# A graph layer with top-k experts: the root's place among the gathers, the order of the first loads, and an early split of two experts' weights

## The chip, the cores and the metric

The kernel runs on one core of a Trainium2 chip. The metric is device time in microseconds of one execution; lower is better. The core's engines are TensorE (PE; its weight loads are PEld), VectorE (DVE), ScalarE (ACT), GpSimd (POOL) and SyncE (SP), each with an instruction queue of its own that runs in order. SP issues the plain DMAs, POOL the indirect ones (gathers and scatter-adds). Engines wait for each other and for DMAs by semaphores.

## The reference

There are 8192 tokens of 256 channels. With an integer adjacency matrix of 8192 x 8192 (a nonzero entry has a chance of 0.000244, so a row has two neighbours on average):

```python
xn = layernorm(x)
keep = (adj > 0) & (cumsum(adj > 0, axis=1) <= 64)
cnt = keep.sum(axis=1)
nb_mean = (keep @ xn) / max(cnt, 1)
xi = leaky_relu(xn @ W_line.T + b_line)
xj = leaky_relu(nb_mean @ W_nb.T + b_nb)
x = x + xi + where(cnt > 0, xj, 0)

xf = layernorm(x)
probs = softmax(xf @ gate_w.T + adaptive_bias)          # 64 experts
topw, topi = top_k(probs, 8); topw = topw / (sum(topw) + 1e-8)
# each expert takes its first 512 tokens in order
y[e] = (silu(buf[e] @ w1[e]) * (buf[e] @ w3[e])) @ w2[e]  # 256 -> 512 -> 256
out = x + sum over a token's kept pairs of topw * y + (silu(xf @ ws1) * (xf @ ws3)) @ ws2
```

All inputs are fp32 or int32.

## The kernel before, in words

The work has three stages: a layer normalisation, a loop over 64 tiles of 128 tokens, and a loop over 64 experts. Every engine's program is written out by hand; `run_steps` (L31) writes the first steps and the last ones out one by one (the token loop's steps 0 to 15 and 56 to 68, in blocks of eight) and the rest as a hardware loop of eight steps a round. In step i an engine does, for several tiles at once, the part of the work that is due: `valid(lag)` tells whether tile i - lag exists, and `i.back(lag)` is that tile.

**Normalisation** (SP L368 to L396, VectorE L830 to L869, ScalarE L635 to L642). Eight chunks of x, 1 MB each, are loaded, normalised and stored to `xn_d` in DRAM. The normalised chunks stand in the second half of the adjacency buffer `adj_sb`, whose two halves hold two adjacency tiles (4 MB each, 128 x 8192 int32, loaded in four parts). Adjacency tile 0 is issued behind the fourth store (L396). Behind the last store SP issues the weights of the token stage (L397 to L403: w_line and w_nb of 256 KB, the gate of 64 KB, ws1, ws3 and ws2 of 512 KB, six biases), then two stores of zeros into spare rows of `rows_d` and `out` (L405 to L408, 640 and 512 KB), waits for all normalised rows to be stored (L409), and issues adjacency tile 1, rows of tile 0, and adjacency tile 2 (L411 to L426). Adjacency tile i waits for the sign of tile i - 2, as it takes that tile's buffer (L383).

**The token loop.** For tile i:
- ScalarE, `sign` (L654): the sign of the adjacency entries as bf16, with a sum by row, the count of neighbours. It needs the tile's DMA and, for its buffer, `sign_free` of tile i - 2.
- VectorE, `find` (L885): a few small instructions on the counts and a search (L899) that gives the positions of a row's first eight nonzero entries. Where a row has more than eight, `find_more` (L935) strikes those out and searches again.
- POOL, `step` (L557): eight indirect gathers of rows of `xn_d` (L529). After the third of them stands `second_root` (L535) for tile i - 3: it waits for the variance of that tile (`mv_done`, L1011 on VectorE), adds a constant (L538) and raises to the power -0.5 (L543).
- ScalarE, `mean_diag` (L687, the identity scaled by 1/count) and `zero_near` (L649, clears the gather buffer of the next tile).
- TensorE: transposes of the tile's own rows (L1246), sums of the gathered rows by products with `mean_diag` (L1252), and the projections (L1271, L1274), of which L1271 adds the biases.
- VectorE, `graph_layer_and_route` (L968): the leaky relu, the residual (L980, L991), mean and variance (L1001, L1011), and for the tile before it the routing weights (L996 to L1020). Then the gate of the shared expert (`gate_hidden`, L1032), the base addition of an older tile (`add_shared`, L1047), and as the last of the step `row_shift` (L1024), which waits for POOL's root and makes the shift of the second normalisation (L1029). The search of the next tile comes behind it.
- ScalarE makes the normalised row from the shift (L696), TensorE transposes it (L1198) and goes on to scores, shared expert and ranks; ScalarE's sign of a later tile comes at the step's head.
- SP stores ranks, rows and the base (L435 to L451).

The biases enter the products as pairs: ScalarE rounds them (L643 to L646, ahead of its first sign, behind a wait for all weights), VectorE makes three small instructions of them (L871 to L878, ahead of its first search), and TensorE waits for both at its head (L1173 to L1176).

**The expert loop.** After the last tile ScalarE stores the totals of the ranks (L730), SP loads the ranks of an expert (L462), VectorE compares them (L1074), TensorE picks rows (L1288), and VectorE makes the ids of the expert's 512 slots (`make_ids`, L1086, last at L1101). POOL gathers the slots' rows from `rows_d` in four gathers (L603). TensorE transposes them (L1341); ScalarE rounds them to a high part (L768) and VectorE takes the low part (L1149, by the helper at L1114). Weights come in two buffers, `w13_sb` (w1 and w3, 512 KB each) and `w2_sb`; SP loads them when the buffer's last split is done (L479 to L488), ScalarE rounds them (`round_w13`, L757; for experts 0 and 1 at L781 to L783), and VectorE makes the low part, two instructions an expert (L1151 to L1154). Each hidden product (L1310) is three matmuls of high and low parts (L1306 to L1308); the first of an expert waits for both splits (L1316). The weight tiles take the memory of the token stage's tiles, `adj_sb` first.

The order around the root, in the kernel:

```python
for k in range(NBR):                                        # L578
    gather(near[:, i.slot(4), k, :], idx[i.slot(4)][:, k:k + 1], near_in[i.slot(4)][k // 4])
    if k == 2 and valid(3):
        second_root(i.back(3))
```

and in `row_shift` (L1026):

```python
dve.wait_ge(root_done, t.n + 1)
...
dve.scalar_tensor_tensor(out=shift[:, :], in0=mv[:, 0:1], scalar=-1.0, in1=rstd[:, :],
                         op0=ALU.mult, op1=ALU.mult).then_inc(shift_done, 1)
```

## Time and profile before

| what | value |
|---|---|
| median of 3 runs | 2430.06 us (2428.66 to 2432.71) |
| the profiled execution's own time | 2429.64 us |
| its span | 2427.9 us |
| TensorE busy | 2072.5 us (85%) |
| VectorE busy | 1792.2 us (74%) |
| ScalarE busy | 1499.6 us (62%) |
| POOL busy | 1351.5 us (56%) |
| bytes moved by DMA | 523.27 MB, mean 216 GB/s |

The profile is one execution. A timeline gives for each instruction its start in us from the span's start, its duration, engine, line, operation, what it writes and reads, and in brackets how long the engine had been idle and what ended that. Instructions of one engine overlap a little where nothing holds them. The token loop's searches run from 77.7 to 1167 us, the first expert product starts at 1244.57 us.

### The profile page before, as it was taken

The numbers are of one execution on the slowest core, as the hardware profiler recorded it, in microseconds if no ns is written. First come the engines' busy times: TensorE is split into PE (matmuls) and PEld (weight loads), VectorE is DVE, ScalarE is ACT, GpSimd is POOL, SyncE is SP. The second block draws the span as 40 slices with busy tenths as digits, with TensorE's granted clock in tenths as the row PEclk, the third lists the DMA queues.
The fourth block names the chain that finished last, engine by engine and source line by source line (L and its number), as shares of the span: only waits on it lengthen the run. The fifth ranks groups of instructions, "written<-read, shape, count | busy, mean of one in ns | idle before, by whom it ended". The sixth has DMA issues, their size and how long they took to land.

```text
span 2427.9 us, 39596 instructions
## 1 busy us (share of the span) xinstructions
PE 2072.5 (85%) x11841; PEld 1685.3 (69%) x11841; DVE 1792.2 (74%) x3458; ACT 1499.6 (62%) x1989; POOL 1351.5 (56%) x1195
## 2 busy tenths in 40 slices
PE   0289669895798398999969999999999999999997
PEld 0266446663566266666648888888888888888886
DVE  5699969897698598999556666766766766666763
ACT  5788468784586387888335555555555555555553
POOL 0366466554465365555326676766655655665664
PEclk9999879997798698999979999999999999999998
DMA  8999659795598297987146666666666666666663
GB/s 344 402 356 338 245 208 345 289 349 197 197 344 307 99 342 301 347 326 279 38 159 152 154 155 162 158 148 159 156 145 161 156 143 161 147 154 161 157 145 35
DMA packets 239553, 523.27 MB, mean 216 GB/s; under 512 B 56230, under 2 KB 158055, under 8 KB 204508
## 3 DMA queue, kind: packets, MB, share of 16 engines
q1 hardware_dynamic: 162060, 428.09, 47.8%
q0 software_dynamic: 77184, 92.56, 20.6%
q8 instruction: 88, 1.44, 0.3%
q14 instruction: 141, 1.16, 0.1%
q10 hardware_dynamic: 80, 0.02, 0.0%
HBM read 510.74 MB, written 63.06 MB: 236 GB/s over the span
## 4 chain that ended last, share of the span: by engine, by line
PE 53%; DVE 21%; issue 10%; POOL 8%; DMA 3%; ACT 2%; POOLq 1%; SPq 1%; DVEq 0%; ACTq 0%
DVE idx L899 16%; PE bank L1306 15%; PE bank L1307 15%; PE bank L1308 15%; POOL near L529 6%; PE bank L1341 2%; PE bank L1234 2%; ACT sign_sb L658 1%; DMA adj_sb<-in_adj 1%; POOL rstd L543 1%; DVE idx_more L928 1%; DVE sign_sb L921 1%; PE bank L1252 1%; DMA near<-xn_d,idx_more 1%; PE bank L1274 1%
## 5 line engine op out<-in xcount | busy, mean ns | idle before, releaser
L529 POOL DMA_INDIRECT near<-xn_d,idx x512 | 526.4, 1028 | 475.6 <-issue 247.6
L899 DVE FIND_INDEX8 idx<-ones,sign_sb 128x8 uint32<-128x8200 bf16 x64 | 556.4, 8694 | 0.0
L658 ACT ACTIVATE sign_sb<-adj_sb,minus_half 128x8192 bf16<-128x8192 int32 x64 | 455.3, 7115 | 111.8 <-DVEq L948 104.9
L603 POOL DMA_INDIRECT gathered<-rows_d,slot_ids x256 | 297.1, 1161 | 378.1 <-DVE slot_ids L1101 243.6
L623 POOL DMA_INDIRECT out<-y_sb,add_ids x256 | 434.7, 1698 | 107.3 <-issue 85.9
L739 ACT ACTIVATE silu<-bank 128x512 f32<-128x512 f32 x256 | 151.8, 593 | 453.4 <-PE bank L1308 453.4
L1306 PE MATMUL bank<-slots_high,w_high 128*128 128x512 f32 x1024 | 407.2, 398 | 11.6 <-issue 9.7
L1308 PE MATMUL bank<-slots_high,w_low 128*128 128x512 f32 x1024 | 400.6, 391 | 0.0
L1307 PE MATMUL bank<-slots_low,w_high 128*128 128x512 f32 x1024 | 400.1, 391 | 0.0
L1120 DVE TENSOR_TENSOR eh_sb<-silu,bank 128x512 f32<-128x512 f32 x256 | 175.4, 685 | 269.4 <-ACT silu L739 269.4
L1114 DVE TENSOR_TENSOR w_low<-w_sb,w_high 128x1024 fp32r<-128x1024 f32 x192 | 234.5, 1222 | 90.2 <-ACT w_high L759 89.4
L1306 PE MATMUL bank<-w_high,eh_high 128*128 128x256 f32 x1024 | 295.6, 289 | 2.8 <-issue 2.8
L1307 PE MATMUL bank<-w_low,eh_high 128*128 128x256 f32 x1024 | 290.3, 284 | 0.0
L1308 PE MATMUL bank<-w_high,eh_low 128*128 128x256 f32 x1024 | 289.9, 283 | 0.0
L1234 PE MATMUL bank<-ws_sb,xf_t 128*128 128x512 f32 x512 | 260.4, 655 | 0.0
L1252 PE MATMUL bank<-mean_diag,near 128*128 128x128 f32 x2048 | 241.9, 277 | 0.4 <-DMA near<-xn_d,idx 0.4
L1252 PEld LDWEIGHTS bank<-mean_diag,near 128*128 128x128 f32 x2048 | 236.3, 194 | 0.7 <-DMA near<-xn_d,idx 0.7
L1306 PEld LDWEIGHTS bank<-slots_high,w_high 128*128 128x128 f32 x1024 | 193.4, 189 | 53.3 <-issue 13.1
L1308 PEld LDWEIGHTS bank<-slots_high,w_low 128*128 128x128 f32 x1024 | 193.1, 189 | 41.3
L1307 PEld LDWEIGHTS bank<-slots_low,w_high 128*128 128x128 f32 x1024 | 193.4, 189 | 37.9
L1306 PEld LDWEIGHTS bank<-w_high,eh_high 128*128 128x128 f32 x1024 | 196.9, 192 | 3.3 <-issue 3.2
L1307 PEld LDWEIGHTS bank<-w_low,eh_high 128*128 128x128 f32 x1024 | 197.3, 193 | 0.0
(141 smaller groups left out, 3435.4 us busy)
## 6 DMA issues: line engine op xcount, KB each, us to landing
adj_sb<-in_adj SPq DMA_DIRECT2D x256, 1024.0 KB
w_sb<-in_w SPq DMA_DIRECT2D x192, 512.0 KB, 4.2
rows_d<-row SPq DMA_DIRECT2D x64, 160.0 KB
sign_sb<-in_x SPq DMA_DIRECT2D x8, 1024.0 KB, 8.3
xn_d<-adj_sb SPq DMA_DIRECT2D x8, 1024.0 KB, 8.0
xn_sb<-xn_d SPq DMA_DIRECT2D x64, 128.0 KB
near<-xn_d,idx POOLq DMA_INDIRECT x512, 6.0
x_sb<-in_x SPq DMA_DIRECT2D x64, 128.0 KB
```

What stands on the lines that cost most here:

```text
L529: pool.indirect_dma_start(out=out_ap, out_offset=None, in_=xn_d, in_offset=bass.IndirectOffsetOnAxis(idx_ap, 0), bounds_check=T - 1, oob_i ...
L603: pool.indirect_dma_start(out=gathered[s][:, q, :], out_offset=None, in_=rows_d, in_offset=bass.IndirectOffsetOnAxis(slot_ids[t.slot(4)][: ...
L623: pool.indirect_dma_start(out=out, out_offset=bass.IndirectOffsetOnAxis(add_ids[t.slot(4)][:, q:q + 1], 0), in_=y_sb[t.slot(2)][:, q, :], ...
L658: act.activation(sign_sb[:, i.slot(2), 0:T], adj_sb[:, i.slot(2), :], ACT.Sign, bias=minus_half[:, :], scale=1.0, accum_out=sign_sum[:, i. ...
L899: dve.max_index(idx[i.slot(4)][:, :], ones8[:, :], sign_sb[:, s, :]).then_inc(idx_ready, 1)
L1114: return dve.tensor_tensor(low, value, high.bitcast(fp32), ALU.subtract)
L1120: dve.tensor_tensor(eh_sb[j % 2][:, :], silu_sb[j % 2][:, :], pe_h3[j % 2][:, :], ALU.mult)\
L1234: last = pe.matmul(ps[:, :], lhsT=xf_t[:, h, :], rhs=w[:, h, :], start=(h == 0), stop=(h == DC - 1))
L1252: last = pe.matmul(ps_sums[:, DC + h, :], lhsT=near[:, s4, k, h * P:(h + 1) * P], rhs=mean_diag[:, t.slot(2), :], start=(k == 0), stop=(k ...
L1306: pe.matmul(ps, lhsT=lh, rhs=rh, start=start, stop=False)
L1307: pe.matmul(ps, lhsT=lh, rhs=rl, start=False, stop=False)
L1308: return pe.matmul(ps, lhsT=ll, rhs=rh, start=False, stop=stop)
```

## The change

Five things are moved; none is added or dropped.
- POOL does the root of tile i - 3 behind the second gather of tile i instead of the third.
- SP issues adjacency tile 1, the rows of tile 0 and adjacency tile 2 ahead of the token stage's weights. The two stores of zeros leave the start.
- The waits for these weights move back: ScalarE rounds the biases in step 0, behind sign 1; VectorE makes its three bias instructions at the end of step 0, behind search 0; TensorE waits in step 1, ahead of the sums of tile 0.
- SP loads w1 and w3 of experts 0 and 1 in step 64 of the token loop, once all signs are done, and stores the zeros there.
- ScalarE rounds these weights behind its store of the totals, and VectorE splits them behind the ids of expert 1, both ahead of the expert loop; in the loop experts 0 and 1 have no split left.

```diff
@@ SP @@
+            for s in range(LN_OUT):
+                sp.wait_ge(ln_stored[s], 16 * (CHUNKS // LN_OUT))
+            adj_load(Tile(0, 1))
...
+            xn_load(Tile(0, 0))
+            adj_load(Tile(0, 2))
             for dst, src in ((w_line_sb, w_line_t), (w_nb_sb, w_nb_t), (gate_sb, gate_t),
                              (ws1_sb, ws1), (ws3_sb, ws3), (ws2_sb, ws2)):
...
-            sp.dma_start(rows_d[T:T + C, :].rearrange("(p q) n -> p (q n)", p=P), zeros[:, :])\
-              .then_inc(spare_out, 16)
-            sp.dma_start(out[T:T + C, :].rearrange("(p q) n -> p (q n)", p=P), zeros[:, 0:CQ * D])\
-              .then_inc(spare_out, 16)
-            for s in range(LN_OUT):
-                sp.wait_ge(ln_stored[s], 16 * (CHUNKS // LN_OUT))
-            adj_load(Tile(0, 1))
...
-            xn_load(Tile(0, 0))
-            adj_load(Tile(0, 2))
...
                 if valid(-3):
                     adj_load(i.back(-3))
+                if valid(1) and not valid(0):
+                    sp.wait_ge(sign_done, NT)
+                    for e in range(2):
+                        for part, src in enumerate((w1, w3)):
+                            sp.dma_start(w13_sb[e][:, part, :, :], src[e:e + 1, :, :].rearrange("e (k p) n -> p (e k) n", p=P))\
+                              .then_inc(w13_in[e], 16)
+                    sp.dma_start(rows_d[T:T + C, :].rearrange("(p q) n -> p (q n)", p=P), zeros[:, :])\
+                      .then_inc(spare_out, 16)
+                    sp.dma_start(out[T:T + C, :].rearrange("(p q) n -> p (q n)", p=P), zeros[:, 0:CQ * D])\
+                      .then_inc(spare_out, 16)
...
                 if i.at_least(2):
                     sp.wait_ge(w13_split, 2 * (i.n - 1))
-                s = i.slot(2)
-                for part, src in enumerate((w1, w3)):
-                    sp.dma_start(w13_sb[s][:, part, :, :], src[bass.ds(i.n, 1), :, :].rearrange("e (k p) n -> p (e k) n", p=P))\
-                      .then_inc(w13_in[s], 16)
+                    for part, src in enumerate((w1, w3)):
+                        sp.dma_start(w13_sb[s][:, part, :, :], src[bass.ds(i.n, 1), :, :].rearrange("e (k p) n -> p (e k) n", p=P))\
+                          .then_inc(w13_in[s], 16)
@@ POOL @@
-                        if k == 2 and valid(3):
+                        if k == 1 and valid(3):
                             second_root(i.back(3))
@@ ScalarE @@
             act.wait_ge(c_pool, N_POOLC)
-            act.wait_ge(weights_in, 16 * 12)
-            act.activation(bias_high[:, :], bias_sb[:, :], ACT.Copy).then_inc(bias_paired, 1)
-            act.activation(ones_pair[:, :], ones_two[:, :], ACT.Copy).then_inc(bias_paired, 1)
...
                 if valid(-1):
                     sign(i.back(-1))
+                if not i.at_least(1):
+                    act.wait_ge(weights_in, 16 * 12)
+                    act.activation(bias_high[:, :], bias_sb[:, :], ACT.Copy).then_inc(bias_paired, 1)
+                    act.activation(ones_pair[:, :], ones_two[:, :], ACT.Copy).then_inc(bias_paired, 1)
...
+            for e in range(2):
+                for part in range(2):
+                    round_w13(Tile(0, e), part)
...
-                if valid(0) and not valid(2):
-                    round_w13(i, 0)
-                    round_w13(i, 1)
@@ VectorE @@
             dve.wait_ge(c_pool, N_POOLC)
-            dve.wait_ge(bias_paired, 2)
...
                 elif valid(0):
                     flag_full(i)
+                if valid(0) and not i.at_least(1):
+                    dve.wait_ge(bias_paired, 2)
...
             make_ids(Tile(0, 1))
...
+            split_w13(Tile(0, 0))
+            split_w13(Tile(0, 1))
...
-                    for part in range(2):
-                        dve.wait_ge(w13_rounded, 2 * i.n + part + 1)
-                        low_part(w13_low[s][:, part, :, :], w13_high[s][:, part, :, :], w13_sb[s][:, part, :, :])\
-                            .then_inc(w13_split, 1)
+                    if i.at_least(2):
+                        split_w13(i)
@@ TensorE @@
             pe.wait_ge(c_pool, N_POOLC)
-            pe.wait_ge(weights_in, 16 * 12)
-            pe.wait_ge(bias_paired, 5)
...
                     s4 = t.slot(4)
+                    if not t.at_least(1):
+                        pe.wait_ge(weights_in, 16 * 12)
+                        pe.wait_ge(bias_paired, 5)
                     pe.wait_ge(xn_in[s4], 16 * (t.round(4) + 1))
```

`split_w13(t)` on VectorE makes the same two instructions as the lines that it replaces, and `round_w13` on ScalarE is the function of before, moved out of the expert step.

## Rows read from the trace of the kernel before

**Rows 1.** Page, part 4: the chain that ended last, shares of the span by line.
```profile
DVE idx L899 16%; PE bank L1306 15%; PE bank L1307 15%; PE bank L1308 15%; POOL near L529 6%; PE bank L1341 2%; PE bank L1234 2%; ACT sign_sb L658 1%; DMA adj_sb<-in_adj 1%; POOL rstd L543 1%; DVE idx_more L928 1%; DVE sign_sb L921 1%; PE bank L1252 1%; DMA near<-xn_d,idx_more 1%; PE bank L1274 1%
```

**Rows 2.** POOL's timeline, one step: start us, us, engine, line, operation [idle before <-releaser].
```profile
240.33 0.99 POOL L529 DMA_INDIRECT near<-xn_d,idx  x1 [3.53 <-DVE idx L899]
241.63 1.09 POOL L529 DMA_INDIRECT near<-xn_d,idx  x1 [0.31 <-issue]
243.02 0.99 POOL L529 DMA_INDIRECT near<-xn_d,idx  x1 [0.30 <-issue]
...
244.47 0.57 POOL L543 TENSOR_TENSOR rstd<-root_sb,minus_half 128x1 f32<-128x1 f32 x1 [0.17 <-POOL root_sb L538]
```

**Rows 3.** VectorE's timeline of the same step.
```profile
242.46 0.18 DVE L1011 BATCH_NORM_AGGREGATE mv<-stats 128x2 f32<-128x6 f32 x1
...
244.21 0.42 DVE L1047 TENSOR_TENSOR base<-bank,x 128x256 f32<-128x256 f32 x1
245.07 0.16 DVE L1029 SCALAR_TENSOR_TENSOR shift<-mv,rstd 128x1 f32<-128x1 f32 x1 [0.44 <-POOL rstd L543]
```

**Rows 4.** ScalarE's timeline of the same step.
```profile
245.26 0.60 ACT L696 ACTIVATE row<-x,shift,rstd 128x256 f32<-128x256 f32 x1 [1.63 <-DVE shift L1029]
```

**Rows 5.** TensorE's timeline of the same step.
```profile
245.91 0.44 PE L1198 MATMUL bank<-ident,row 128*128 128x128 f32 x2 [1.30 <-ACT row L696]
```

**Rows 6.** VectorE's timeline of a step in the hardware loop, near 670 us.
```profile
669.74 0.42 DVE L1047 TENSOR_TENSOR base<-bank,x 128x256 f32<-128x256 f32 x1
670.07 0.15 DVE L1029 SCALAR_TENSOR_TENSOR shift<-mv,rstd 128x1 f32<-128x1 f32 x1
```

**Rows 7.** Line 1029, what its engine waited for: us in total, times.
```profile
  POOL rstd L543: 76.8, 51
```

**Rows 8.** DMA issues from 53 to 56 us: out<-in, queue, count, KB each, us to landing.
```profile
xn_d<-adj_sb SPq DMA_DIRECT2D x1, 1024.0 KB, 8.9
```

**Rows 9.** Windows, 62 to 110 us: busy us of PE, PEld, DVE, ACT, POOL; clock; DMA share; GB/s.
```profile
62.00:110.00 48.00, 7.42 (x37) 6.74 (x37) 29.57 (x27) 33.77 (x14) 16.40 (x17) 1.00 1.02 404
```

**Rows 10.** ScalarE's timeline of the start.
```profile
69.28 0.68 ACT L645 ACTIVATE bias_high<-bias_sb 2x576 fp32r<-2x576 f32 x1 [14.98 <-DMA bias_sb<-in_gate_b]
...
99.69 1.89 ACT L651 ACTIVATE near<-zeros 128x2048 f32<-128x2048 f32 x1
104.62 7.12 ACT L658 ACTIVATE sign_sb<-adj_sb,minus_half 128x8192 bf16<-128x8192 int32 x1 [3.05 <-DMA adj_sb<-in_adj]
```

**Rows 11.** Page, part 6: the experts' weight loads, KB each, median us to landing.
```profile
w_sb<-in_w SPq DMA_DIRECT2D x192, 512.0 KB, 4.2
```

**Rows 12.** VectorE's timeline of the start.
```profile
71.48 0.81 DVE L877 SCALAR_TENSOR_TENSOR bias_pair<-bias_low,second,bias_first 2x576 fp32r<-2x576 f32 x1
...
89.60 8.69 DVE L899 FIND_INDEX8 idx<-ones,sign_sb 128x8 uint32<-128x8200 bf16 x1
...
112.26 8.69 DVE L899 FIND_INDEX8 idx<-ones,sign_sb 128x8 uint32<-128x8200 bf16 x1
```

**Rows 13.** VectorE's timeline at expert 0.
```profile
1239.30 0.17 DVE L1145 COPY w_slot<-gathered 128x4 f32<-128x4 f32 x1 [7.27 <-DMA gathered<-rows_d,slot_ids]
...
1242.16 2.36 DVE L1114 TENSOR_TENSOR w_low<-w_sb,w_high 128x1024 fp32r<-128x1024 f32 x2 [0.25 <-ACT w_high L759]
```

**Rows 14.** POOL's timeline at expert 0: the third and the fourth gather.
```profile
1231.90 0.95 POOL L603 DMA_INDIRECT gathered<-rows_d,slot_ids  x1 [0.31 <-DVE slot_ids L1101]
1233.15 0.95 POOL L603 DMA_INDIRECT gathered<-rows_d,slot_ids  x1 [0.31 <-issue]
```

**Rows 15.** TensorE's timeline: the first expert product.
```profile
1244.57 0.79 PE L1306 MATMUL bank<-slots_high,w_high 128*128 128x512 f32 x1 [1.87 <-DVE w_low L1114]
```

**Rows 16.** The tile gathered, whole run: its DMAs from issue to landing.
```profile
DMA to landing us min/median/max: 2.8/3.0/6.7
```

**Rows 17.** POOL's timeline in the expert loop: a gather.
```profile
1303.21 2.02 POOL L603 DMA_INDIRECT gathered<-rows_d,slot_ids  x1 [0.30 <-issue]
```

**Rows 18.** VectorE's timeline at the same moment.
```profile
1303.19 1.22 DVE L1114 TENSOR_TENSOR w_low<-w_sb,w_high 128x1024 fp32r<-128x1024 f32 x1
```

More of the change, by code:

```diff
@@ L731, in _, with round_w13 @@
                .then_inc(totals_out, 16)
+            def round_w13(t, part):
+                act.wait_ge(w13_in[t.slot(2)], 32 * (t.round(2) + 1))
+                act.activation(w13_high[t.slot(2)][:, part, :, :], w13_sb[t.slot(2)][:, part, :, :], ACT.Copy)\
+                   .then_inc(w13_rounded, 1)
+            for e in range(2):
+                for part in range(2):
+                    round_w13(Tile(0, e), part)
             def expert(i, valid):
@@ L1109, in _, with low_part, split_w13 @@
             make_ids(Tile(0, 1))
+            def low_part(low, high, value):
+                return dve.tensor_tensor(low, value, high.bitcast(fp32), ALU.subtract)
+            def split_w13(t):
+                s = t.slot(2)
+                for part in range(2):
+                    dve.wait_ge(w13_rounded, 2 * t.n + part + 1)
+                    low_part(w13_low[s][:, part, :, :], w13_high[s][:, part, :, :], w13_sb[s][:, part, :, :])\
+                        .then_inc(w13_split, 1)
+            split_w13(Tile(0, 0))
+            split_w13(Tile(0, 1))
             def expert(i, valid):
-                def low_part(low, high, value):
-                    return dve.tensor_tensor(low, value, high.bitcast(fp32), ALU.subtract)
                 def gated(t, j):
```

33 lines of the change are left out of this document (15 added, 18 removed).

## The prediction, made before the changed kernel was built or run

> **What bounds the kernel now.** I read the page first: its chain of work that ended last by line, then the timelines of single engines in one step of the token loop, the start and the hand-over to the experts. The chain [rows 1] passes through VectorE's search (L899) and POOL's gathers (L529, root L543) in the first half and through TensorE's expert products (L1306 to L1308) in the second. The change leaves the expert loop's body as it is, so what it can move lies in the token loop, its start, and the passage into expert 0.
>
> In an ordinary step POOL issues three gathers, the third from 243.02 to 244.01, then does root and power, which end at 245.04 [rows 2]. VectorE's last work before it, the base addition, ends at 244.63, and the shift starts at 245.07 [rows 3]. The search of the next tile stands behind that shift in VectorE's own order. So POOL's third gather holds VectorE up, though the variance (L1011) was ready at 242.64 [rows 3], just ahead of the second gather's end at 242.72 [rows 2]. The sign on ScalarE and TensorE's transposes hang on the same shift: ScalarE sat idle 1.63 us for it, TensorE 1.30 us for the row made from it [rows 4, 5].
>
> **Part 1, the root behind the second gather.** Root and power (1.0 us from the third gather's end to theirs) now start at about 242.75 and are over at 243.75, 1.3 us earlier. The shift then no longer waits for POOL; late next is VectorE itself, whose order still has two products and the base addition ahead of the shift. How soon the shift can follow is shown by a step in which it waited for nothing: base addition at 669.74, shift at 670.07, so 0.33 us from start to start [rows 6]. In the ordinary step it is 245.07 less 244.21, or 0.86 [rows 3]. One step gains 0.53 us, not the 1.3 us (0.99 and the gap of 0.30) of the gather that is passed. In the steps of the hardware loop, where the wait is some 0.04 shorter, it is 0.49.
>
> The shift waited for the root 51 times, 76.8 us in all [rows 7]. Taken apart by step: 41 ordinary waits of 0.30 to 0.45 us, 14 in steps written out and 27 in the loop; three of some 17 us behind a second round of gathers; two of 1.67; one of 0.67 and one of 0.55; and two at the start (3.27 and 0.61), counted in part 2. The 14 give 14 x 0.53 = 7.4, the 27 give 27 x 0.49 = 13.2. The five long ones each lose one gather and its gap, 1.3 us: 6.5. The last two lose their wait and 0.09, which gives 0.76 and 0.64. Sum: **28.5 us**. In the other steps VectorE waited for the exponential or for its own instructions, and I cost those at nothing. Low end: the shift can't move up against the base addition and only the idle time goes, 0.09 less in 41 steps and half of the long ones, about 21; high end 30, if the steps I leave out gain a little.
>
> Covers: a step that is shorter by 0.5 still leaves ScalarE and TensorE over a microsecond and 0.8 of their waits [rows 4, 5], and both hang on the same shift. Gathers three to eight start where they did, since root plus gather only change places. If those covers were gone, the gain would stop at what is left of them, nothing more.
>
> **Part 2, the start.** The adjacency tiles are ahead of the weights on SP's queue, and what needs the weights waits later: ScalarE's rounding after sign 1, VectorE's bias pair after search 0 and ahead of search 1, TensorE ahead of the sums of tile 0. Queued behind VectorE's new wait is search 1, and behind that the index gathers and every later step.
>
> Nothing of adjacency tile 1 can be issued before the last normalised rows are stored, since they leave from its buffer: 54.3 plus 8.9, so 63.2 [rows 8]. In the stretch after it the queue moves 404 GB/s [rows 9], and it delivers in the order of issue: 2.16 MB of weights behind the stores give 63.2 + 5.3 = 68.5, and ScalarE's wait for them ended at 69.28 [rows 10]. With the change the queue runs empty at 63.2. A 0.5 MB load on a quiet queue takes 4.2 us [rows 11], 1.3 of it for bytes, so I charge 2.9 us, and 0.5 as an estimate for SP's issuing, before the bytes of tile 1 flow: 63.2 + 3.4 + 10.4 = 77.0. Tile 2 and one 0.13 MB tile follow: 87.7. Then the weights: 93.0. Sign 0 can run from the end of the normalisation on, and search 0 with it, some 15 us earlier than now, but search 1 is behind the bias pair: 93.0, plus 3.0 us for the two roundings and the three bias instructions (69.28 to 72.29, [rows 10, 12]), plus 0.4 for the small instructions ahead of a search, gives 96.4 against 89.60 [rows 12]. Sign 3 needs search 1 over, since the scale made from its count and then the zeroing (1.89, [rows 10]) stand ahead of it on ScalarE: 96.4 + 8.7 + 0.3 + 1.9 = 107.3 against 104.62, so search 3 starts 2.7 us later than at 112.26 [rows 12]. From there to search 5 the order is sign 3, projection, sign 4, sign 5, exponential, in which the root isn't: I carry 2.4 us of lateness to search 5, with both start waits inside it. **Cost 2.4 us.** The two stores of zeros (1.18 MB, 2.9 us of queue) leave this stretch, which is inside that sum as the empty queue's counterpart. Best end: the weights come early enough to stop nobody, and search 3 hangs on tile 3's bytes alone, 1.3 us earlier than now. Worst: the weights come 3 us later than I say, cost 5.5.
>
> **Part 3, the weights of experts 0 and 1.** Six DMAs (four of 0.5 MB, the two stores) enter SP's queue in step 64, ahead of the rank, row and base stores of that step. Those stores free slots that are written again two to four tiles later, and nothing else on SP's queue is waited for at once, so I cost them at nothing; if that cover were gone it would be one load's 4.2 us [rows 11], once. The loads run in the drain of the token loop, in which neither adjacency nor neighbours are fetched any more. POOL's queue gets no new instruction. ScalarE's four roundings fall behind its last store of ranks, where it waits for rows anyway. VectorE's four splits stand between the ids of expert 1 and the first rows. Two took 2.36 us [rows 13], so four take 4.7. The ids are ready by 1231.6, as the gather at 1231.90 shows, which names them [rows 14]; the splits are over at 1236.3 and the rows come later.
>
> At the first product TensorE waited 1.87 us for those splits [rows 15]: that wait goes. The fourth gather of expert 0 starts at 1233.15 [rows 14] and its rows are there at 1239.2 (VectorE's copy follows at 1239.30, [rows 13]), 6.1 us, against 3.0 in the median of all 256 gathers [rows 16], as 3 MB of weights were moving; two thirds of these are now out of the way, so at most 3.1 us more. Against this stands a collision: gathers three and four of expert 0 now meet the splits. A gather that started with such a split (1303.19, 1.22 us) lasted 2.02 us and ended 0.82 us after the split's end [rows 17, 18]. With 2.0 instead of 0.95 for both, the fourth gather lands at about 1231.9 + 2.0 + 0.3 + 2.0 + 2.0 = 1238.2 (2.0 being what is left of 3.0 behind a gather's own 0.95), 1.0 us earlier. **Gain 2.9 us**, between 0.7 and 5.0.
>
> The Trainium skill, "SBUF — State Buffer", section "Who interferes with whom", says that a VectorE instruction with two SBUF inputs and a GpSimd instruction that reads SBUF exclude each other for the whole instruction. By that the splits, which follow each other, could hold a gather until the fourth is over; the trace agrees for one split (2.02 us against 0.95), and no row here shows four in a row. By the rule at its hardest the term would be 0.7 instead of 2.9 us.
>
> **The sum.** The profiled execution took 2429.6 us, 0.4 less than the median of the runs shown, its span 2427.9. Less 28.5, plus 2.4, less 2.9: 29.0 us less, **2400.6 us**. The median of runs may come out 0.4 above.
>
> **Rivals.**
> The start pays: the bytes of the weights come with those of tile 2, and the bias pair holds nobody up. For it: sign 0 and search 0 do move up by 15 us. Against it: the order of landing above, good to 0.8 us. Search 3 comes 1.3 us early instead of 2.7 late, and the total is 2396.9 (2400.6 - 3.7).
>
> The splits shut POOL out until the fourth is over. For it: the stretched gather [rows 17, 18]. Against it: POOL may get in between two splits. The third gather ends 0.82 us behind the last split, at 1237.1, the fourth lands at 1237.1 + 0.3 + 3.0 = 1240.4, 1.2 later than now, and of part 3 there remain 1.87 - 1.2 = 0.7: 2402.8. The page of the Trainium skill named in part 3 would have it so.
>
> The change doesn't do what it says: the root, moved up, waits for the variance and the shift still waits for the root. For it: the variance ends only 0.08 us ahead of the second gather. Against it: the root would have to start 0.8 us after that to reach the shift. Were half of part 1 lost so, 2414.9.
>
> Slower than before: the root's wait stands in POOL's queue ahead of gathers three to eight. If the variance is late, these gathers, and with them TensorE's sums and everything behind, are late too. POOL idles 3.53 us a step [rows 2], so it decides from a lateness of about 4 us on, against an advance of 0.08 now; with 5 us late in each of 60 steps the loop would lose 60 x 1 instead of gaining 28, some 2490. Nothing in the profile makes the variance that late.
>
> **How the numbers follow.** Forecast 0.62, start pays 0.13, splits shut out 0.13, half lost 0.08, slower 0.04. The ends of the three terms don't fall together; 21 to 30, minus 1.3 to plus 5.5 and 0.7 to 5.0 give 2393 to 2410, which takes in the first three cases and leaves out the last two and the corners. About 0.2%, or 4.9 us, is what a measurement of this kernel can tell. The first four cases are all faster by more than that; with a little for the unforeseen: faster 0.95, within 0.2% 0.02, slower 0.03.
>
> **What would show it.** Right: the root behind two gathers, no wait of the shift for POOL in ordinary steps, searches 14.25 us apart; ScalarE's bias rounding near 93 and search 1 near 96; no wait for splits at the first expert product and its two gathers near 2 us. Wrong: searches more than 14.5 us apart (another engine holds the step), search 1 before 90 (the landing order fails), or a first product less than 1 us nearer to the last ids than now.

## The result, and the profile after

The changed kernel takes 2393.31 us (median of 4 runs, 2391.16 to 2399.41) against 2429.56 us (2428.66 to 2432.71): a ratio of 0.985, 95% interval 0.983 to 0.987, 36.2 us less. The forecast was 2400.6 with a range of 2393 to 2410, so the time lies at the range's lower edge, 0.3 us inside it. The profiled execution is the longest of the four, 2399.41 us; against the profiled one of before that is 30.2 us less, where 29.0 were forecast. One execution among all those reported here, of root_ahead below, took 3538.84 us at a mean granted clock of 0.566, where the others of that kernel had 0.956 to 0.960; why is not known, and it is left out of that kernel's median. The stretches of the two executions (the drain is what lies between the last search and the copy of the totals, the passage what lies between that copy and the first expert product):

| stretch (us) | before | after | difference |
|---|---|---|---|
| to the start of search 5 | 141.92 | 144.67 | +2.75 |
| search 5 to search 63 | 1016.8 | 982.2 | -34.6 |
| search 63 to the copy of the totals (drain) | 61.45 | 60.75 | -0.7 |
| totals to the first expert product (passage) | 24.38 | 21.00 | -3.4 |
| first product to the end | 1183.3 | 1189.1 | +5.8 |

In the chain that ended last, by line, the search has fallen from 16% to 4% and the root is gone [rows 1]:

```profile
PE bank L1323 15%; PE bank L1324 15%; PE bank L1325 15%; DVE idx L898 4%; PE bank L1248 3%; POOL near L534 2%; PE bank L1358 2%; PE bank L1269 2%; PE bank L1291 1%; DVE idx_more L927 1%; DVE sign_sb L920 1%; DVE u_sb L1034 1%; PE bank L1229 1%; DMA near<-xn_d,idx_more 1%; DVE lz_sb L975 1%
```

**One step of the token loop.** The timelines of POOL, VectorE, ScalarE and TensorE in an ordinary step of after (start, us, engine, line, operation, idle time before it and what ended it), which answer to [rows 2 to 5]:

```profile
255.14 1.08 POOL L534 DMA_INDIRECT near<-xn_d,idx  x1 [0.30 <-issue]
256.31 0.26 POOL L543 TENSOR_SCALAR root_sb<-mv 128x1 f32<-128x1 f32 x1
256.75 0.57 POOL L548 TENSOR_TENSOR rstd<-root_sb,minus_half 128x1 f32<-128x1 f32 x1 [0.17 <-POOL root_sb L543]
...
255.96 0.18 DVE L1010 BATCH_NORM_AGGREGATE mv<-stats 128x2 f32<-128x6 f32 x1
257.72 0.41 DVE L1046 TENSOR_TENSOR base<-bank,x 128x256 f32<-128x256 f32 x1
258.05 0.15 DVE L1028 SCALAR_TENSOR_TENSOR shift<-mv,rstd 128x1 f32<-128x1 f32 x1
...
258.23 0.60 ACT L702 ACTIVATE row<-x,shift,rstd 128x256 f32<-128x256 f32 x1 [1.07 <-DVE shift L1028]
...
258.89 0.44 PE L1212 MATMUL bank<-ident,row 128*128 128x128 f32 x2 [0.76 <-ACT row L702]
```

The power is over at 257.32, 0.73 us ahead of the shift, and the shift follows the base addition by 0.33 us with no wait. ScalarE's and TensorE's waits have shrunk by the same half microsecond (1.63 to 1.07, 1.30 to 0.76). What the shift's line waited for in the whole run [rows 7]:

```profile
  POOL rstd L548: 52.6, 6
```

Of 51 waits 6 are left; one is the 4.14 us ahead of search 4, three are the long ones behind a second round of gathers, and two are of 0.37.

**The start.** ScalarE's and VectorE's timelines of after [rows 10, 12], and the windows 58 to 66 and 100 to 110 us of after (busy us of PE, PEld, DVE, ACT, POOL, clock, DMA share, GB/s):

```profile
75.37 7.12 ACT L660 ACTIVATE sign_sb<-adj_sb,minus_half 128x8192 bf16<-128x8192 int32 x1 [12.46 <-DMA adj_sb<-in_adj]
...
93.30 0.68 ACT L669 ACTIVATE bias_high<-bias_sb 2x576 fp32r<-2x576 f32 x1 [10.71 <-DMA bias_sb<-in_gate_b]
97.66 7.12 ACT L660 ACTIVATE sign_sb<-adj_sb,minus_half 128x8192 bf16<-128x8192 int32 x1 [1.39 <-DVEq L947]
107.43 7.11 ACT L660 ACTIVATE sign_sb<-adj_sb,minus_half 128x8192 bf16<-128x8192 int32 x1
...
96.55 8.68 DVE L898 FIND_INDEX8 idx<-ones,sign_sb 128x8 uint32<-128x8200 bf16 x1
115.05 8.69 DVE L898 FIND_INDEX8 idx<-ones,sign_sb 128x8 uint32<-128x8200 bf16 x1
130.32 0.16 DVE L1028 SCALAR_TENSOR_TENSOR shift<-mv,rstd 128x1 f32<-128x1 f32 x1 [4.14 <-POOL rstd L548]
144.67 8.69 DVE L898 FIND_INDEX8 idx<-ones,sign_sb 128x8 uint32<-128x8200 bf16 x1
```

```profile
58.00:66.00 8.00, 0.17 (x1) 0.08 (x1) 4.86 (x6) 4.91 (x3) 0.00 (x0) 1.00 0.55 208
100.00:110.00 10.00, 4.35 (x21) 4.29 (x22) 10.00 (x9) 9.55 (x5) 2.99 (x3) 1.00 0.65 246
```

ScalarE stands 10.71 us before the biases, so search 1 starts at 96.55 and not at 89.60, and sign 3 at 107.43. The queue, full in the trace of before [rows 9], has two holes: 208 GB/s before tile 1 can be issued, and 246 GB/s later, as tile 4 is issued only when sign 2 is over.

**The passage to the experts.** POOL's, VectorE's and TensorE's timelines of after [rows 13 to 15]:

```profile
1199.40 1.68 POOL L608 DMA_INDIRECT gathered<-rows_d,slot_ids  x1 [0.30 <-DVE slot_ids L1109]
1201.38 1.96 POOL L608 DMA_INDIRECT gathered<-rows_d,slot_ids  x1 [0.30 <-issue]
...
1199.04 4.62 DVE L1121 TENSOR_TENSOR w_low<-w_sb,w_high 128x1024 fp32r<-128x1024 f32 x4
...
1205.38 1.33 PE L1358 MATMUL bank<-ident,gathered 128*128 128x128 f32 x5 [1.85 <-DMA gathered<-rows_d,slot_ids]
1208.61 0.78 PE L1323 MATMUL bank<-slots_high,w_high 128*128 128x512 f32 x1
```

The first product waits for no split any more; the two gathers beside the four splits took 1.68 and 1.96 us instead of 0.95 each, and the rows of the fourth land 2.0 us behind its end.

### The profile page after: what moved, and what is told of

The parts are those of the page before. It is cut to its first block, busy times and chain, and to the rows that moved or that the text cites. A ratio compares the mean times of both kernels' runs of the same rounds, so it can differ in the third digit from the quotient of the medians.

```text
span 2397.7 us, 39595 instructions
## 1 busy us (share of the span) xinstructions
PE 2066.5 (86%) x11841; PEld 1681.0 (70%) x11841; DVE 1787.1 (75%) x3458; ACT 1499.5 (63%) x1989; POOL 1325.2 (55%) x1195
## 4 chain that ended last, share of the span: by engine, by line
PE 59%; issue 18%; DVE 13%; POOL 3%; DMA 3%; ACT 2%; SPq 1%; DVEq 1%; POOLq 0%; ACTq 0%
PE bank L1323 15%; PE bank L1324 15%; PE bank L1325 15%; DVE idx L898 4%; PE bank L1248 3%; POOL near L534 2%; PE bank L1358 2%; PE bank L1269 2%; PE bank L1291 1%; DVE idx_more L927 1%; DVE sign_sb L920 1%; DVE u_sb L1034 1%; PE bank L1229 1%; DMA near<-xn_d,idx_more 1%; DVE lz_sb L975 1%
## 5 line engine op out<-in xcount | busy, mean ns | idle before, releaser
L608 POOL DMA_INDIRECT gathered<-rows_d,slot_ids x256 | 278.7, 1089 | 406.8 <-issue 203.4
L628 POOL DMA_INDIRECT out<-y_sb,add_ids x256 | 426.7, 1667 | 107.4 <-issue 86.1
```

The costliest lines, as they stand in the source:

```text
L608: pool.indirect_dma_start(out=gathered[s][:, q, :], out_offset=None, in_=rows_d, in_offset=bass.IndirectOffsetOnAxis(slot_ids[t.slot(4)][: ...
L628: pool.indirect_dma_start(out=out, out_offset=bass.IndirectOffsetOnAxis(add_ids[t.slot(4)][:, q:q + 1], 0), in_=y_sb[t.slot(2)][:, q, :], ...
```

## The experiments

All runs after the first comparison were timed in five rounds. Times are in us, and the stretches are from each run's one profile: "search 3" and "search 5" are their starts, "totals" is the copy of the totals to the first product, "experts" from there to the end. The ratio is to executions of before timed beside the run, whose medians were 2430.28 to 2432.5.

| run | search 3 | search 5 | 5 to 63 | totals | experts | median | ratio to before, 95% |
|---|---|---|---|---|---|---|---|
| before | 112.26 | 141.92 | 1016.8 | 24.38 | 1183.3 | 2429.56 | |
| after | 115.05 | 144.67 | 982.2 | 21.00 | 1189.1 | 2393.31 | 0.983 to 0.987 |
| after_again | 115.45 | 145.08 | 983.8 | 20.82 | 1182.6 | 2393.15 | 0.983 to 0.986 |
| root_only | 111.56 | 140.02 | 982.6 | 24.30 | 1182.8 | 2392.61 | 0.983 to 0.985 |
| no_root | 114.72 | 146.52 | 1016.0 | 21.04 | 1185.8 | 2432.22 | 0.9995 to 1.0013 |
| start_undone | 110.24 | 138.77 | 984.4 | 20.85 | 1181.2 | 2388.30 | 0.982 to 0.984 |
| bias_early | 111.27 | 139.73 | 982.6 | 20.82 | 1183.2 | 2391.38 | 0.983 to 0.985 |
| gap_bias | 109.63 | 138.29 | 983.4 | 20.91 | 1182.4 | 2389.05 | 0.981 to 0.984 |
| split1_late | 115.15 | 144.77 | 983.5 | 19.88 | 1184.8 | 2395.00 | 0.983 to 0.986 |
| root_first | 114.88 | 143.34 | 978.2 | 20.86 | 1183.2 | 2389.65 | 0.982 to 0.984 |
| root_ahead | 114.79 | 141.81 | 976.1 | 20.94 | 1186.4 | 2383.49 | 0.978 to 0.981 |
| best | 109.30 | 138.36 | 980.3 | 19.84 | 1182.9 | 2385.53 | 0.979 to 0.982 |
| best_unroll | 107.98 | 137.04 | 947.7 | 19.98 | 1171.9 | 2339.66 | 0.961 to 0.964 |
| best_ahead | 108.91 | 137.31 | 940.6 | 19.77 | 1172.5 | 2334.84 | 0.959 to 0.962 |

**root_only: the kernel before with the root alone moved.**

```diff
-                        if k == 2 and valid(3):
+                        if k == 1 and valid(3):
```

> The kernel before with only the root moved behind the second gather. Theory: the whole 34.6 us that the token loop lost between the two traces (search 5 to search 63, 1016.8 to 982.2) is the root's, also the six or so that I had costed at nothing in the steps behind a loop boundary. So search 5 stays at 141.9, the stretch from there to search 63 is 981 to 984, and the time 2394 to 2397. Rival: the 28.5 of the sum are the root's and the other 6 came from the changed start or from luck in how instructions arrive at the loop boundaries: stretch 987 to 990, time about 2401.

The stretch from search 5 to 63 is 982.6, so the loop's whole gain is the root's and the rival falls. One thing I had not said: search 5 comes 1.9 us earlier too (140.02), since the two start waits of the shift shrink as well. The time, 2392.61 us, is that of the whole change: one line does all of it. It lies 1.4 us under the 2394 to 2397 expected, no more than the earlier search 5 gives.

**no_root: the whole change but the root.**

```diff
-                        if k == 1 and valid(3):
+                        if k == 2 and valid(3):
```

> The changed kernel with the root back behind the third gather, so only the new order of the start and the early weights remain. Theory: start +2.75, drain and passage -4.1, token loop 1016 to 1018 as before: about 2428 (2426 to 2430), no change by the measurement. Rival: some 6 us of the loop's gain belong to the start and stay: about 2422.

The loop takes 1016.0 again and the time is that of before (ratio 1.0004), but 2432.22 lies above the 2426 to 2430 expected. Search 5 is at 146.52, 4.6 us later than before, where I had put 2.75: the 2.75 of after already hold the root's 1.9. So the new start costs 4.6 us and the early weights save 3.4; together they give nothing that can be measured.

**start_undone and bias_early: which half of the new start costs.** The first puts all twelve loads back ahead of the wait for the last stores, the roundings ahead of sign 0 and VectorE's three bias instructions ahead of search 0:

```diff
-            for s in range(LN_OUT):
-                sp.wait_ge(ln_stored[s], 16 * (CHUNKS // LN_OUT))
-            adj_load(Tile(0, 1))
...
             for dst, src in ((w_line_sb, w_line_t), (w_nb_sb, w_nb_t), (gate_sb, gate_t),
                              (ws1_sb, ws1), (ws3_sb, ws3), (ws2_sb, ws2)):
...
+            for s in range(LN_OUT):
+                sp.wait_ge(ln_stored[s], 16 * (CHUNKS // LN_OUT))
+            adj_load(Tile(0, 1))
...
+            act.wait_ge(weights_in, 16 * 12)
+            act.activation(bias_high[:, :], bias_sb[:, :], ACT.Copy).then_inc(bias_paired, 1)
...
             sign(Tile(0, 0))
```

The second leaves the weights behind tile 2 and loads the six bias rows with tile 0:

```diff
                 if c == 3:
                     adj_load(Tile(0, 0))
+                    for r in range(2):
...
+                            sp.dma_start(bias_sb[r:r + 1, part * D:min((part + 1) * D, 2 * D + E)],
+                                         src.rearrange("(a n) -> a n", a=1)).then_inc(bias_in, 16)
...
-                    act.wait_ge(weights_in, 16 * 12)
+                    act.wait_ge(bias_in, 16 * 6)
```

> The changed kernel with weights and biases issued again ahead of the wait for the last stores of the normalisation, and their rounding again ahead of the first sign; the two stores of zeros stay late. Theory: in the trace of after the DMA rate falls to 264 and 152 GB/s from 58 to 66 us and to 246 from 100 to 110, in the trace of before it stays near 400; with the weights back in the first gap and without the 1.2 MB of zeros (2.9 us at 400 GB/s) tile 1 lands near 79, search 1 starts near 87, search 3 near 109.4, search 5 near 139: about 5.7 us under after, 2387 to 2389. Rival: the loop takes up a start that is earlier (it is bound by the stages behind the search by then): search 5 still near 142 to 144, 2391 to 2393.

> The changed kernel with the six bias rows alone loaded with tile 0, on a semaphore of their own; the weights stay behind tile 2. Theory: what costs in the new start is that ScalarE and VectorE stand before the biases: sign 2 started at 97.66 though its tile was there at about 88, and tile 4 is issued only after it. So search 1 near 83, sign 2 near 88, sign 3 near 102.5, search 3 near 110, search 5 near 139, about 5 us under after: 2387 to 2390. Rival: what costs is that the weights stand between tiles 2 and 3 in the queue: search 1 near 83, but search 3 still at 113 to 115 and search 5 at 143 to 145, 2391 to 2394.

Both start the loop earlier: search 5 at 138.77 and 139.73 against 144.67 and 145.08 in the two traces of the changed kernel. ScalarE's timeline of bias_early shows what held it up before:

```profile
82.28 0.67 ACT L670 ACTIVATE bias_high<-bias_sb 2x576 fp32r<-2x576 f32 x1
86.98 7.12 ACT L661 ACTIVATE sign_sb<-adj_sb,minus_half 128x8192 bf16<-128x8192 int32 x1 [1.75 <-DMA adj_sb<-in_adj]
103.63 7.12 ACT L661 ACTIVATE sign_sb<-adj_sb,minus_half 128x8192 bf16<-128x8192 int32 x1 [7.15 <-DMA adj_sb<-in_adj]
```

Sign 2 starts at 86.98, 10.7 us earlier than in after, and sign 3 now waits 7.15 us for its tile. So the wait for the biases on ScalarE is what costs most, 4.9 to 5.4 us at search 5: 4.5 KB of biases stood behind 2.1 MB of weights, and a sign stood behind the biases. The weights between tiles 2 and 3 cost less; the next run puts that at some 1.4 us. The times follow in size (2388.3 and 2391.4 against 2393.2), but the intervals overlap, and bias_early's 2391.38 lies in the range that its rival gave; the traces carry this verdict, not the times.

**gap_bias: weights in the queue's gap and biases with tile 0.** The edit of bias_early, and besides:

```diff
+            for dst, src in ((w_line_sb, w_line_t), (w_nb_sb, w_nb_t), (gate_sb, gate_t),
...
             for s in range(LN_OUT):
                 sp.wait_ge(ln_stored[s], 16 * (CHUNKS // LN_OUT))
...
             sign(Tile(0, 0))
             zero_near(Tile(0, 0))
+            act.wait_ge(bias_in, 16 * 6)
+            act.activation(bias_high[:, :], bias_sb[:, :], ACT.Copy).then_inc(bias_paired, 1)
```

> The changed kernel with the weights issued ahead of the wait for the last stores of the normalisation, into the time in which the queue is empty, and the six bias rows with tile 0 on a semaphore of their own, rounded behind sign 0. Theory: with the weights back in the gap, sign 0 held ScalarE until the biases had landed (69.46) and tile 2 was issued only at 77.47, with 322 GB/s from 70 to 80 us; here sign 0 starts near 54, tile 2 is issued near 65 and tiles 1 to 3 land without a gap: search 1 near 87, search 3 near 108, search 5 near 137 (138.77 with the weights alone back, 139.73 with the biases alone): 2386 to 2388. Rival: search 5 is by then bound by the projection and the stages behind it and not by tile 3: 138.5 to 139.5, 2388 to 2390.

Search 1 at 88.16, search 3 at 109.63, search 5 at 138.29, the time 2389.05: the rival, if 0.2 us under its 138.5. Against bias_early, search 5 comes 1.4 us earlier with the weights out from between tiles 2 and 3. Against start_undone, search 3 is 0.6 us better and search 5 0.5. The first wait left behind search 3 is the shift's for POOL at 122.73, 1.98 us.

**after_again: the changed kernel unedited.**

> The changed kernel again, unedited. Theory: the expert loop took 5.8 us longer in the profile of after than in that of before (1189.1 against 1183.3 from the first product to the end) by chance: its steps at the loop's boundaries, where instructions arrive, differ from run to run (one took 24.91 us, its like 20.7 to 21.5). So here the loop takes 1181 to 1186, search 5 is at 144.7 and the stretch to search 63 at 982 to 984 again. Rival: the early weights of experts 0 and 1 cost the expert loop those microseconds in every run: 1188 to 1190 again.

The experts take 1182.6, so the 5.8 us were that one execution's. VectorE's copies of the ids in the trace of after show where 3.5 to 4.2 of them lay, against the other boundary steps' 20.7 to 21.4 in before:

```profile
1766.12 0.16 DVE L1174 COPY add_ids<-slot_ids 128x4 uint32<-128x4 uint32 x1
1791.03 0.16 DVE L1174 COPY add_ids<-slot_ids 128x4 uint32<-128x4 uint32 x1
1808.97 0.16 DVE L1174 COPY add_ids<-slot_ids 128x4 uint32<-128x4 uint32 x1
```

A step at a turn of the expert loop (where one round of the hardware loop ends and the next begins) took 24.91 us where the next took 17.94; in after_again the same step took 22.34.

**split1_late: only expert 0's weights split early.**

```diff
             split_w13(Tile(0, 0))
-            split_w13(Tile(0, 1))
...
-                    if i.at_least(2):
+                    if i.at_least(1):
                         split_w13(i)
```

> The changed kernel with the weights of expert 1 split where they were before, behind expert 1's rows; those of expert 0 stay early. Theory: the four subtractions hold up the third and fourth gather of expert 0 (1.68 and 1.96 us against 0.95), and the transposes wait 1.85 us for the fourth's rows, so with two of them gone the fourth gather takes 0.95 to 1.2 us, the first product starts 0.7 to 1.5 us sooner behind the totals (19.5 to 20.3 against 21.0), and the time is that of after within 1.5 us. Rival: the gathers are slow by what the DMA carries then (w13 and the rest), not by VectorE: the fourth again near 1.9 us and the first product at 21.0.

POOL's, VectorE's and TensorE's timelines of this run:

```profile
1200.75 1.68 POOL L608 DMA_INDIRECT gathered<-rows_d,slot_ids  x1 [0.31 <-DVE slot_ids L1109]
1202.73 0.95 POOL L608 DMA_INDIRECT gathered<-rows_d,slot_ids  x1 [0.30 <-issue]
...
1200.39 2.35 DVE L1121 TENSOR_TENSOR w_low<-w_sb,w_high 128x1024 fp32r<-128x1024 f32 x2
...
1205.67 1.33 PE L1357 MATMUL bank<-ident,gathered 128*128 128x128 f32 x5 [0.83 <-DMA gathered<-rows_d,slot_ids]
```

The third gather, beside a split, took 1.68 us again; the fourth, started as the splits end, 0.95. TensorE's wait for the rows falls from 1.85 to 0.83 and the first product stands 19.88 behind the totals, not 20.8 to 21.0. The theory holds in the trace. The time, 2395.00 us, is 1.9 above after_again where 1.5 was allowed, but the two intervals overlap; 1 us is too little for the times to show.

**root_first and root_ahead: where the root's place stops paying.** First `k == 0` in place of `k == 1`, then the call ahead of the loop over the gathers:

```diff
+                    if valid(3):
+                        second_root(i.back(3))
                     for k in range(NBR):
...
-                        if k == 1 and valid(3):
-                            second_root(i.back(3))
```

> The changed kernel with the root behind the first gather, not the second. In the trace of after the variance stands 3.3 us behind the search's end and the second gather ends 3.4 us behind it, so POOL would now wait about 1.3 us for the variance with seven gathers still to come. Theory: nothing more is to be had, since the shift waits for POOL in 6 steps of 64 only, and the gathers that come 1.2 us later still land ahead of the sums, as POOL stands idle 2.6 to 2.9 us in each step: the same time as after, within 2 us, 14.23 a step. Rival: the later gathers are late for the sums and TensorE waits for them, some 1.2 us in each of 58 steps: slower than after by up to 70 us.

> The changed kernel with the root ahead of all eight gathers, so that POOL waits some 3.4 us for the variance before it gathers anything. Theory: the sums of a tile start about 11.5 us behind its last gather (1099.14 against 1086.7, root behind the first gather), landing takes about 6, so gathers that come 1.3 us later still have room, and the long steps, where POOL comes to the root late, lose another gather's 1.3 each: 976 to 978 from search 5 to search 63, 2387 to 2390. Rival (the side on which the root's wait pushes POOL back): eight gathers and the root behind the variance take 3.4 + 1.2 + 10.4 = 15.0 us of a step of 14.23, so POOL becomes the bound and steps take 14.4 to 15.0: slower than after by 10 to 45 us.

POOL's timeline in an ordinary step of root_ahead:

```profile
1097.72 0.99 POOL L534 DMA_INDIRECT near<-xn_d,idx  x1 [0.30 <-issue]
1101.50 0.26 POOL L543 TENSOR_SCALAR root_sb<-mv 128x1 f32<-128x1 f32 x1 [2.79 <-DVE mv L1010]
```

POOL now waits 2.8 us and more for the variance in ordinary steps, and these take what they took in after: 14.23 written out, 14.28 to 14.44 in the loop. My rival's sum was wrong: eight gathers may run on under the next search, since POOL's next call is the next variance, 14.23 us later, not the next ids. Ordinary steps gain nothing, as expected, but more is to be had than the 2 us that I allowed root_first: each gather that the root passes is worth 1.3 us at search 4 and 1.4 to 1.7 us in each of the three steps with a second round of gathers (54.28, 52.80 and 51.04 us for the first of them in after, root_first and root_ahead).

**best, best_unroll, best_ahead: a kernel that beats both.** best joins gap_bias, root_first and split1_late. best_unroll writes 16 steps out in a turn of the loops, best_ahead also puts the root ahead of the gathers:

```diff
-        Tile.UNROLL = 8
+        Tile.UNROLL = 16
```

> All that the runs so far showed to be worth something together: weights in the queue's gap and biases with tile 0, the root behind the first gather, only expert 0's weights split early. Theory: the terms add up, since they lie in different stretches: from 2389 (weights and biases, search 5 at 138.3, its stretch to search 63 at 983.4) the root behind the first gather takes 1.3 in the start and 5.2 in the loop (978.2), the late split 1.0 (totals to first product near 20): about 2382, 2380 to 2385. Rival: the start's 1.3 are already gone with the earlier weights and the split's 1.0 is lost behind the rows: 2384 to 2386.

> The kernel best with 16 steps instead of 8 written out in a turn of the token and expert loops, so that fewer steps end with a jump. Theory: the long steps at loop boundaries (19.1 to 21.5 us against 14.28, VectorE idle 4.6 to 5.0 with nothing else to wait for, in four token steps; 20.7 to 24.9 against 17.94 in the expert loop) are the fetch of instructions behind a jump, so three of four go in each loop: 15 to 25 us under best. Rival: the instructions come in at a fixed rate and the stall only moves into the written-out steps: the time of best within 5 us.

> The kernel best_unroll with the root ahead of all eight gathers. Theory: the gain of the earlier root adds to that of the written-out steps, since it lies in the start and in the three long steps (51.04, 51.55 and 51.72 us with the root ahead against 52.80, 53.27 and 53.24 with it behind the first gather), 1.5 to 1.8 us in each: the stretch from search 5 to 63 near 942.7 (947.67 less 5.0), 2333 to 2336. Rival: without the pauses at the jumps POOL, which has eight gathers behind the variance, is caught up by the next search: steps over 14.23 and the stretch 947 or more, 2339 or more.

best is at 2385.53, 7.8 us under after: 0.5 above the 2380 to 2385 of the theory, and where the rival put it. Search 5 is at 138.36, so the root's 1.3 at the start did not add to the earlier weights, as the rival had it; the split's gain is there (19.84), which the rival had lost. The loop took 980.3 and not 978.2, and the drain 62.4 us instead of 60.8, as in root_first: some 50 us into it the granted clock is 0.50 for a while, and ScalarE's tanh waits 4.03 us for TensorE instead of 2.45. best_unroll takes another 45.9 us off, well beyond the 15 to 25 expected: 32.6 in the token loop and 11.0 in the experts. Its long steps at the boundaries 24, 40 and 48 are 14.23 us (19.2 to 19.4 in best), and nearly all ordinary ones, 14.28 to 14.44 in best, are 14.23 as well. With 64 tiles, 16 steps a round leave a single round to the hardware loop (steps 32 to 47) where there were five, so no jump back is left in it. Fewer instructions ran too; the head of the page of best and of best_unroll:

```profile
span 2383.8 us, 39595 instructions
```

```profile
span 2337.3 us, 36809 instructions
```

So what a jump costs and what the instructions of a loop with a counter cost are not told apart here. best_ahead, 2334.84 us, is the fastest, 95.4 us or 4% under the 2430.28 of before beside it; its 940.6 from search 5 to 63 is better than the 942.7 expected.

## Why the prediction was right, and where it was off

**Part 1, the root.** The step's mechanism is shown by the edit alone (root_only and no_root). Its size was short: 34.6 us from search 5 to search 63 where the sum has 28.5 and its range ends at 30. Ordinary steps gained what the working said: 15 written-out ones 8.25 us together (8.2 forecast), 25 in the loop 11.7 or 0.47 each (0.49 forecast), the five long ones 6.4 (6.5 forecast). The mis-sized term is "in the other steps VectorE waited for the exponential or for its own instructions, and I cost those at nothing": the 13 periods at the loop's turns and just behind them gained 8.3 us, where my list left 2.1 (three ordinary waits at turns and the 0.64). Most of that is of two kinds. VectorE's timeline at a turn, first of before, then of after:

```profile
464.59 0.16 DVE L1029 SCALAR_TENSOR_TENSOR shift<-mv,rstd 128x1 f32<-128x1 f32 x1 [0.40 <-POOL rstd L543]
470.20 0.15 DVE L890 TENSOR_SCALAR count<-sign_sum 128x1 f32<-128x1 f32 x1 [5.45 <-issue]
```

```profile
456.88 0.15 DVE L1028 SCALAR_TENSOR_TENSOR shift<-mv,rstd 128x1 f32<-128x1 f32 x1
461.61 0.15 DVE L889 TENSOR_SCALAR count<-sign_sum 128x1 f32<-128x1 f32 x1 [4.59 <-issue]
```

The shift's wait goes here too, and the idle time behind the turn, which ends by no wait that the profile shows, did not take it back; it even shortened (5.45 to 4.59; 4.98 in root_only). At the turns ahead of searches 24, 40 and 48 it is 5.4 to 5.6 us in both kernels with the root behind the third gather, and 4.6 to 5.0 in all ten traces with the root earlier and eight steps a round, so this goes with the root too. Why it does stays open. The other kind is the second step behind a turn, 15.46 us in before at searches 33 and 49, 14.96 and 14.95 in no_root, 14.44 with the root moved. There the granted clock matters; the windows from 2 us ahead of search 33 on, of before and of after (busy us of PE, PEld, DVE, ACT, POOL, clock, DMA share, GB/s):

```profile
653.11:655.11 2.00, 2.00 (x5) 1.44 (x5) 1.97 (x10) 1.80 (x2) 1.69 (x2) 0.50 0.84 340
655.11:657.11 2.00, 2.00 (x6) 1.44 (x6) 2.00 (x2) 0.40 (x1) 1.43 (x2) 0.50 1.04 429
657.11:659.11 2.00, 2.00 (x11) 1.50 (x10) 2.00 (x1) 0.94 (x3) 1.59 (x2) 0.50 0.99 413
```

```profile
640.50:642.50 2.00, 2.00 (x6) 1.65 (x6) 1.97 (x9) 1.81 (x2) 1.69 (x2) 0.55 0.92 360
642.50:644.50 2.00, 2.00 (x8) 1.32 (x7) 2.00 (x2) 0.46 (x2) 1.42 (x2) 0.60 0.97 410
644.50:646.50 2.00, 2.00 (x14) 1.58 (x13) 2.00 (x1) 2.00 (x5) 1.60 (x2) 1.00 1.02 426
```

TensorE had idled 2.80 us (before) and 2.63 us (after) for ScalarE's copy of the sums and then ran at 0.50, the level of 1.2 GHz: in before for all of the three windows, in after for less than two. The transposes, ScalarE's next sign and the exponential hang on it, and that is the exponential VectorE waited 0.93 us for. In no_root, with the root where it was before, the same three windows read 0.50, 0.73 and 1.00, there is no such wait, and the step takes 14.96. So of the three steps of this kind (searches 33, 49 and 56), (15.46 - 14.96) + (15.46 - 14.95) + (15.50 - 14.77), or 1.7 us, were the clock in the profiled execution of before and not the root; whether its other executions show it is not recorded. It is not tied to the root's place either: in root_ahead the step behind search 49 took 16.91 us where the others with an early root took 14.44, and the clock there is 0.50 from 915 to 924 us.

**Part 2, the start.** Up to search 3 the times came as worked out: the rounding at 93.30 (93.0 forecast), search 1 at 96.55 (96.4), sign 3 at 107.43 (107.3), search 3 2.8 us later (2.7). The first of them is partly luck: sign 1 started at 75.37, where tile 1 was charged until 77.0, and from there to the rounding it took 17.9 us and not 16.0. Behind search 3 a step failed, the order to search 5 "in which the root isn't". The root is in it, as the shift ahead of search 4 in no_root shows:

```profile
131.28 0.16 DVE L1028 SCALAR_TENSOR_TENSOR shift<-mv,rstd 128x1 f32<-128x1 f32 x1 [5.43 <-POOL rstd L548]
```

This wait was 3.27 us in before and 4.14 in after. With the root behind the third gather, the 2.5 us of lateness at search 3 grew to 4.6 at search 5 (no_root), and the root's new place took 1.9 back. That 2.75 us are left, near the 2.4 forecast, is two misses that cancel: the new order of loads costs 4.6 us, nearly twice its term. The rival "the start pays" fell: tile 3's bytes alone would have let search 3 go near 111 (bias_early), and the bias pair did hold it up.

**Part 3, the experts' weights.** 3.4 us against 2.9. The wait of 1.87 us for the splits is gone, and the gathers took 1.68 and 1.96 us against the 2.0 charged to each, so the rows came a little sooner than charged. The rival by which the splits shut POOL out until the fourth is over would have ended the third gather 0.82 us behind 1203.66; it ended at 1201.08, 1.4 us before the fourth split began (1202.44), and the fourth gather at 1203.34. So the rule of the Trainium skill, "SBUF — State Buffer", section "Who interferes with whom", is borne out as far as a split slows a gather that meets it (1.68 to 1.96 us against 0.95, and 0.95 once the splits are fewer); that a row of them shuts POOL out to the end is not what these rows show. Each of the three stretched gathers ended 0.81 or 0.82 us behind the end of one split (1200.26 and 1202.53 in after, 1201.61 in split1_late), as the one of [rows 17, 18] did, while the next split, where there was one, was already running. The six DMAs that I cost at nothing cost nothing: the drain took 60.75 us with them and without them (root_only).

**The rest.** I put nothing on the drain; it gained 0.7, in root_only too. Some 0.5 of that is the shift's wait behind search 63: the list of part 1 adds up to 50 waits, and this is the 51st. The expert loop was taken as unchanged, and it is, but one execution of it may be 5.8 us longer than another: the profiled 2399.41 owes its closeness to 2400.6 to that. By the medians the forecast was 7.3 us too high, nearly all of it the loop's term. That the total still lies inside the range is luck: the low end had room for a start that gains 1.3 us and a passage that gains 5.0, and the loop used that room up. The root waiting for the variance came about at the turns (1.3 to 1.7 us) and, by 0.2 to 0.4 us, in a few other steps, and the shift waited for nothing there; POOL's gathers pushed back did not, and root_ahead shows that POOL can wait 2.8 us in each ordinary step without the step getting longer.

## What to carry to other kernels

Before a wait is moved or removed, list every step in which it occurs, the odd ones at loop turns too: an idle stretch that looks as if it would swallow a gain need not, and a term "costed at nothing" deserves an upper bound. When loads are put in another order, look at what waits for the last of them: here six bias rows of 1 KB and less came behind 2 MB of weights and shared their semaphore, and loading them early on a semaphore of their own was worth 5 us of the start. Try each part of a combined change alone; here one moved line did everything, and the other two parts cancelled. And check the terms one by one even when the total comes out near: here two pairs of misses cancelled in one part.

## What the runs showed of the hardware that I had not expected

Loops with eight steps a round are dear here: with sixteen, which leave the hardware loop a single round, the token loop lost 32.6 us and the expert loop 11.0, and nearly all the steps inside, 14.28 to 14.44 us each before that, took 14.23. Which part of it is the jump is not shown. TensorE's clock after a pause of 2.6 to 2.8 us stayed at the lower of its two levels for nearly 7 us in the trace of before and some 3.5 us in that of after, in the same step. In a step of root_ahead it was there for some 10 us. An indirect gather that meets VectorE's subtractions slows from 0.95 to 1.7 to 2.0 us and ends 0.8 us behind one of them; it is not held until the last of them ends.
